# GpSimd instead of VectorE adds the loaded updates to the transposed weight matrix in the last batch

### What does this kernel compute?

```python
xn = _layernorm(x)                      # x: (8, 512, 512)
s = attention(xn)                       # 8 heads of 64; softmax of scores and of a rank-one score, mixed per head
...
top_w, top_idx = jax.lax.top_k(logits, 2)                 # 2 of 8 experts for each token
weighted = softmax(expert_atom_weights) @ atoms * sigmoid(importance)      # (8, 4096)
vals = jnp.einsum('tk,tks->ts', rw, weighted[top_idx])
contrib = segment_sum((xt[:, cols] * vals).T, rows, 512)  # rows, cols from mask_idx
g = silu(xt @ W.T + contrib.T)
out = x + s * g
```

### What was edited?

`piece(n)` moves from VectorE's program to GpSimd's, with the same waits, operands and order of the tiles. GpSimd calls it twice at the end of each of the last eight steps, after `one_head_rows`, the scatters and `scatter_pairs` of that step, and before the read of the list behind the loop. VectorE had called it up to three times in a step, in seven steps, and once behind the loop; it now waits there for all 16 pieces.

```diff
 # GpSimd
+            def piece(n):
+
+                c, r = DP_ORDER[n]
+                if n == NC:
+                    for half in range(2):
+                        pool.wait_ge(ao_out[half], 16 * (B - 1))
+                if n == 3 * NC:
+                    work_wait(pool, work_full, ("qt", NG - 1))
+                pool.wait_ge(stage_in[n % STAGES], 16 * (n // STAGES + 1))
+                cols = slice(r * P, (r + 1) * P)
+                pool.tensor_tensor(DPv[:, c, :, cols], stage[n % STAGES][:].rearrange("p r e -> p e r"),
+                                  WT[:, c, cols].unsqueeze(1).broadcast_to((P, E, P)), op=ALU.add).then_inc(dp_made, 1)
+
             for g in range(FIRST, NG):
...
                 if g >= 0 and g % H == 3:
                     scatter_pairs(g // H)
+                if g >= NG - H:
+                    for m in range(2):
+                        piece((g - NG + H) * 2 + m)
 # VectorE
-            def piece(n):
...
-            LATE_PIECES = {1: 2, 2: 1, 3: 1, 4: 3, 5: 3, 6: 3, 7: 2}
...
-                    done = sum(LATE_PIECES.get(m, 0) for m in range(h))
-                    for m in range(LATE_PIECES.get(h, 0)):
-                        piece(done + m)
...
             take_values(NG - 1)
-            piece(NC * NC - 1)
             dve.wait_ge(ao_made, NG)
+            dve.wait_ge(dp_made, NC * NC)
```

### Where does the old version spend its time?

One profiled execution on the slowest core, in us unless ns is written; L12 is line 12 of the kernel. 1 busy time (PEld: TensorE's weight loads), 2 busy tenths in 40 slices (PEclk: granted clock), 3 DMA queues, 4 the chain that ended last, 5 costly groups with the idle time before them and its releaser, 6 DMA issues.

```text
span 1230.7 us, 21363 instructions
## 1 busy us (share of the span) xinstructions
PE 1047.0 (85%) x6536; PEld 885.8 (72%) x6537; DVE 799.3 (65%) x1811; ACT 593.0 (48%) x1691; POOL 518.6 (42%) x611
## 2 busy tenths in 40 slices
PE   2976897898897898898898898884899999988988
PEld 1855676787786787787787677773688888866776
DVE  3573685685685685686685575798644444457888
ACT  2033575576575676676576577654211111112221
POOL 2044263364363463364363353523433333316664
PEclk9567898898898998999898889876899999999999
DMA  9612031112122112122122110443445454549997
GB/s 252 247 75 53 18 36 35 36 32 40 35 33 38 36 31 40 36 34 37 36 32 31 27 19 2 154 121 113 122 165 162 165 163 162 162 143 316 373 348 287
DMA packets 66938, 130.55 MB, mean 106 GB/s; under 512 B 13992, under 2 KB 23368, under 8 KB 65640
## 3 DMA queue, kind: packets, MB, share of 16 engines
q1 hardware_dynamic: 49280, 93.66, 25.4%
q0 software_dynamic: 17584, 35.94, 10.6%
HBM read 76.67 MB, written 52.90 MB: 105 GB/s over the span
## 4 chain that ended last, share of the span: by engine, by line
PE 50%; POOL 13%; DVE 11%; DMA 10%; ACT 8%; issue 8%; SPq 0%; POOLq 0%; DVEq 0%; ACTq 0%
PE O L802 6%; PE sg L974 5%; PE work L677 5%; PE sg L976 5%; PE sg L975 5%; DMA upd_d<-scv,sci 5%; POOL pair_d L619 4%; PE work L694 3%; PE sg L763 3%; PE work L695 3%; PE work L696 3%; PE cb L677 3%; DMA FY<-y_d,FI 3%; POOL KG L578 2%; PE sg L764 2%
## 5 line engine op out<-in xcount | busy, mean ns | idle before, releaser
L1337 DVE TENSOR_REDUCE NM<-sg 128x1 f32<-128x512 f32 (+3 forms) x256 | 118.9, 486 | 132.7 <-PE sg L765 129.1
L1083 ACT ACTIVATE PT<-sg,NM 128x512 f32<-128x512 f32 (+3 forms) x256 | 133.5, 526 | 94.0 <-DVE NM L1337 93.8
L802 PE MATMUL O<-V,CTS 128*128 128x64 f32 x1280 | 177.5, 280 | 0.1
L802 PEld LDWEIGHTS O<-V,CTS 128*128 128x128 f32 x1280 | 166.4, 200 | 0.2 <-ACT CTS L1102 0.2
L1356 DVE SCALAR_TENSOR_TENSOR PT<-GT,RR,PT 128x512 f32<-128x512 f32 (+3 forms) x256 | 153.4, 620 | 2.3
L578 POOL TENSOR_SCALAR KG<-KRX,onehot 24x512 fp32r<-24x512 f32 x64 | 117.5, 1838 | 45.3 <-PE sg L780 41.1
L1094 ACT ACTIVATE GT<-sg,NMG 128x512 f32<-128x512 f32 (+3 forms) x256 | 134.9, 538 | 2.3 <-PE sg L780 1.7
L1207 ACT ACTIVATE XGTH<-work 128x512 fp32r<-128x512 f32 x72 | 43.1, 599 | 190.8 <-PE work L677 190.8
L677 PE MATMUL work<-ident,DP 128*128 128x128 f32 x384 | 70.3, 321 | 71.6 <-POOL DP L546 32.2
L974 PE MATMUL sg<-DPH,XGTH 128*128 x288 | 121.8, 423 | 6.1 <-DVE XGTL L1670 5.7
L1681 DVE TENSOR_SCALAR stage<-sg,GG 128x512 f32<-128x512 f32 x72 | 54.1, 751 | 109.3 <-PE sg L976 56.1
(11 more groups left out here) (230 smaller groups left out, 2579.6 us busy)
## 6 DMA issues: line engine op xcount, KB each, us to landing
y_d<-stage SPq DMA_DIRECT2D x72, 256.0 KB, 2.0
X<-in_L_attn_x SPq DMA_DIRECT2D x32, 256.0 KB
xn_d<-XN SPq DMA_DIRECT2D x32, 256.0 KB, 2.0
upd_d<-CTS SPq DMA_DIRECT2D x8, 1024.0 KB, 10.6
stage<-upd_d SPq DMA_DIRECT2D x16, 512.0 KB, 4.8
FA<-ao_d SPq DMA_DIRECT2D x32, 256.0 KB, 5.3
FX<-in_L_attn_x SPq DMA_DIRECT2D x32, 256.0 KB, 5.2
out<-FO SPq DMA_DIRECT2D x32, 256.0 KB, 4.4
```

Source lines behind the costliest of these rows:

```text
L802: last = pe.matmul(O[:, i, :], CTS[:, g % 2, o:o + P], V[:, n % 3, j, h // REP, :], start=j == 0, stop=j == i)
L1083: act.activation(PT[g % 2][:, OFF[i]:OFF[i] + w], SG[bank][:, at_:at_ + w], ACT.Exp, bias=NM[:, g % 2, i:i + 1], accum_out=LS[:, g % 2, 0, ...
```

### What were the times without the change?

| | before |
|---|---|
| time, median of 3 | 1230.66 us |
| profiled execution, its own time | 1232.7 us |
| its span | 1230.7 us |
| TensorE busy (matmul) | 1047.0 us, 85% |
| VectorE busy | 799.3 us, 65% |
| ScalarE busy | 593.0 us, 48% |
| GpSimd busy | 518.6 us, 42% |
| VectorE additions of `piece` (line 1501) | 16, 32.1 us |
| last head's values taken (line 1366) | 845.0 us from the span's start |
| `TLI` and `GL` copied (lines 1663, 1664) | 847.3 to 847.65 us |

### What did the forecast say?

VectorE was taken to bound the last batch, but GpSimd's pieces, KG, pairs and collisions would end at about 853 us, bringing the lists at about 857 instead of 847.6 us: 8 us later, 1238 us, range 1222 to 1258.

### Did it help?

Run time went up by 1.8%.

The changed kernel takes 1255.43 us (median of 4 runs, 1252.01 to 1258.22), the kernel before 1230.38 us beside it (4 runs, 1226.65 to 1234.98). The ratio is 1.0178, 95% interval 1.0139 to 1.0217: slower, with 2% inside the interval; the medians differ by 25 us. Of all the runs told here two were in a slower state, both of the kernel with one fill a piece, whose median includes them; the ratios leave them out.

A forecast was written before the change was run, and what follows sets the result against it.

The forecast's parts named there:

- step on the two engines: GpSimd's pieces meet VectorE's softmax combining in every head: 5 us added to GpSimd, VectorE loses part of its gain.
- freeing VectorE could end the heads some 10 us earlier: Last batch: all 16 additions, 32 us of work, leave VectorE; heads could end some 10 us earlier, not all gained.
- a piece costs GpSimd 3.3 us: GpSimd's addition of 1,024 elements: 2.5 us plus a surcharge for the 32-byte jump, 3.3 us; 53 us for 16.
- `KG` comes late and holds TensorE up: In the last heads, KG queues behind pieces and the pairs on GpSimd and holds TensorE up; no separate size given.
- the list comes after the last piece: GpSimd's list read, at 814 us before, follows the last piece (about 853 us); lists at about 857 instead of 847.6 us.
- little changes from the lists to the experts' matmuls: Stage behind the lists, up to the experts' matmuls: little changes there.
- the predicted 8 us: Whole kernel: the sum of the terms is 8 us later, giving 1238 us.

The follow-up runs named there:

- one fill a piece: Each of the changed kernel's 16 GpSimd additions replaced by one constant fill of the same piece, without reads; 1205.37 us, 0.9883 of the kernel before.
- three fills a piece: Each of the changed kernel's 16 GpSimd additions replaced by three constant fills, each waiting for the one before; 1215.64 us, 1.0002 of the kernel before.

### Why was the prediction right in direction, and where its step on the two engines failed?

The main cause, as shown: while GpSimd adds from two tensors in SBUF, VectorE's instructions with two inputs in SBUF stand still, for 40 us in the last batch. With GpSimd filling the same places for as long, but reading nothing, these waits were zero and the ratio to the kernel before was 1.0002 instead of 1.018. The fills leave out the operands and keep the queue. That they also have gaps between them is not what ended the waits: with a single fill a piece, without gaps, the waits were zero too, and with each addition split into four and a gap behind each, 11.9 us of waits were left.

The Trainium skill, "SBUF — State Buffer", section "Who interferes with whom", says that a VectorE instruction with two SBUF inputs contends with a GpSimd instruction that reads SBUF and not with one that only writes it. The runs agree: over the last batch the combining of 512 columns took 1.51 us in the mean with GpSimd's additions and 0.75 with its fills. The same page has the loser blocked for the whole of the other's instruction; here a subtraction of 8 elements was blocked through five of GpSimd's instructions in a row, 13.6 us, and the measurement decides.

Point by point:

- That freeing VectorE could end the heads some 10 us earlier was right as a possible gain: with a single short fill a piece in place of the additions the heads were 12.2 us shorter, and the kernel took 0.9883 of the time before. The change itself got none of it: its heads were 27.8 us longer.
- That a piece costs GpSimd 3.3 us, for the jump of 32 bytes, was too much: it took 2.89 us, 46.9 us for 16 against the 53 predicted. The whole surcharge that VectorE pays was put on top of 2.5 us, and only about 0.4 us was there; how much of that is the jump no run shows.
- That GpSimd loses 5 us to the collisions and VectorE part of its gain is the step that failed, by the side that pays and by its size. GpSimd's 16 pieces took 1.9 us more than 16 times the shortest (2.95 us in the mean against 2.83); VectorE waited for 40 us, more than the whole 32 us it had given away. The row behind the 5 us showed GpSimd as the loser (`KG` took 4.90 us beside VectorE's pieces). With GpSimd's pieces issued back to back, VectorE was the loser. The trace of the kernel before had that side too, in earlier batches, where GpSimd makes a subtraction of two tensors: VectorE's four ratios of a head (`RR`) took 1.31 us beside it, against a median of 0.21 (VectorE's and GpSimd's timelines before).

```profile
690.32 1.31 DVE L1349 SCALAR_TENSOR_TENSOR RR<-LS,hs,RL 128x4 f32<-128x4 f32 x1
```

```profile
690.34 1.27 POOL L551 TENSOR_TENSOR DP<-DP 128x512 f32<-128x512 f32 x1
```

- That `KG` comes late and holds TensorE up, and that the list comes after the last piece, is not what set this time. In the changed kernel `KG` waited for TensorE (11.7 us in one place), and the list was read at 863.4 us, 12 us before the last value. The step is real but hidden: with three fills a piece, where the waits were gone and the queue kept, the copy of the list came 12.1 us later after the batch before than with one fill, and the gain was nil.
- That little changes from the lists to the experts' matmuls was right: 24.1 and 24.2 us from the copy of the list to the end of `DPL`.

So the predicted 8 us were the lateness of the list behind GpSimd's queue (857 less 847.6 us, by the prediction's own terms rather 9), when the measured 25 us came from the waits. The time, 1255.43 us, lies within the range because that was wide enough for a GpSimd later still, not because the sum was right: that part was luck.

TensorE ran slower on top. The windows of the kernel after (columns: us, then busy us and instructions of TensorE, its weight loads, VectorE, ScalarE and GpSimd, then the granted clock, DMA share and GB/s):

```profile
817.00:826.00 9.00, 1.60 (x12) 1.15 (x11) 9.00 (x1) 0.00 (x0) 9.00 (x4) 0.76 0.86 57
826.00:835.00 9.00, 2.71 (x14) 2.62 (x14) 7.93 (x28) 2.45 (x7) 0.12 (x1) 0.50 0.44 176
...
862.00:871.00 9.00, 7.33 (x37) 7.17 (x36) 4.92 (x10) 3.36 (x11) 2.26 (x2) 0.50 0.04 10
```

While VectorE's subtraction of 8 elements waits, TensorE is busy for 1.6 of 9 us, and in the next window its granted clock is 0.50, the lower level of 1.2 GHz. At the end the clock is 0.50 again: from the last head's ratios to its last value it took 10.8 us. In the kernel with three fills a piece it took 5.4 us, in a stretch (817 to 826 us) with a granted clock of 1.00. That the lower clock follows from the waits is argued, not tried apart.

### What carries over to other kernels?

Before work goes from VectorE to GpSimd, look at what VectorE runs meanwhile: an instruction with two inputs in SBUF waits for GpSimd's additions from two tensors in SBUF, and a run of them without a gap can hold it up for the whole run (13.6 us here), even where each is short (0.81 us). Price the move as GpSimd's time seen from VectorE, not only as GpSimd's own queue. And look at what stands behind the moved work in GpSimd's queue, for it can take back the gain even where the engines don't collide (here 12 us to the list).

### What did the runs show of the hardware that was not expected?

Cutting each addition of GpSimd into four of 0.81 us left VectorE with waits of 5.8, 7.4 and 7.6 us. A wait of GpSimd for its own completion, worth about 0.1 us an instruction, ended these long waits: VectorE's waits in the instructions that combine the softmaxes, the ratios and that subtraction fell from 27.5 to 11.9 us in all.

GpSimd's fills were not free for VectorE in every case. With one fill a piece, a conversion of 72 numbers with one input in SBUF took 5.27 us, and ended with GpSimd's run of fills, a `KG` and fills (VectorE's and GpSimd's timelines, the first two fences). In the kernel before it took 0.20 us, and beside the additions split in four 7.59 us (third fence). Whether it waited for the fills or for the `KG` was not tried apart.

```profile
787.09 5.27 DVE L1489 TENSOR_SCALAR eji<-ejf 128x72 int32<-128x72 f32 x1
```

```profile
787.10 1.87 POOL L633 MEMSET DP<- 128x1024 f32 x2
788.92 1.59 POOL L578 TENSOR_SCALAR KG<-KRX,onehot 24x512 fp32r<-24x512 f32 x1
790.44 1.86 POOL L633 MEMSET DP<- 128x1024 f32 x2
```

```profile
801.56 7.59 DVE L1493 TENSOR_SCALAR eji<-ejf 128x72 int32<-128x72 f32 x1
```
